# Windowed attention with a fused feed-forward: queries negated and normalised ahead of the scores, layer norm's factors moved into weights, the mask in quadrants, another order of the queues

## The chip, the core and the metric

One NeuronCore of a Trainium2 chip runs the whole program, from one launch. The metric is the device time of that launch in microseconds (us). The core has five engines with a queue each: PE (TensorE, matrix products), DVE (VectorE), ACT (ScalarE), POOL (GpSimd) and SP (which here only issues DMAs). An engine works through its own queue in order; semaphores make it wait for the others.

## What is computed

Eight sequences of 256 tokens with 128 features. A small dilated self-attention with 16 heads of 8 comes first, then a layer norm, then two layers of the following, and a last residual and norm:

```python
def _layer(x, wqkv, qs, ksc, wo, lg, lb, w1, b1, w2, b2):
    h = shift_token(x)
    q, k, v = split(h @ wqkv)                    # 8 heads of 64
    q = l2norm(q) * qs ; k = l2norm(k) * ksc
    q, k = rotary_xpos(q, k)
    o = local_attention(q, k, v)                 # scores * 8, windows of 64, one window back, softmax
    x = x + o @ wo
    h = shift_token(x)
    h = (h - mean) / sqrt(var + 1e-05) * lg + lb
    a, g = split(h @ w1 + b1)
    return x + (a * gelu(g)) @ w2 + b2
```

## The kernel before, in words

The two layers of eight sequences make 16 steps, n = 0 to 15; a sequence has two tiles, t = 0 and 1, of 128 tokens. Everything between the first attention and the end is software pipelined: each engine has a function `body(u, norm)`, which issues in a fixed, hand-written order pieces of four steps at once: u (projections and rotation), p = u - 1 (scores and softmax), o = u - 2 (second half of attention, output projection, layer norm) and f = u - 3 (feed-forward). `walk` runs `body` for u = 3 to 10 with norm = False and for u = 11 on with norm = True, where each turn also normalises and stores one finished sequence (`norm_statistics`, `norm_output`). A turn of `body` is called a step below. u = 16 to 18 drain the pipeline.

The pieces that the prediction names, with the engine and the tile they write:

- DVE: `rotate` (rot_c, rot_s) multiplies projections in PSUM by the rotary tables. `sum_squares` (ss, ssf) sums squares per head and puts a floor under them. `row_max` (smax, nbias) takes the row maximum of the scores and multiplies it by the scale sc8 to get the exponential's bias; `scale_of_q` (sc) makes that scale from the inverse norm of q. `gate` (wqkv_sb), `invert_sums`, `normalize_o` (o_sb), `copy_qT`, `copy_kT`, `copy_paT`, `add_attention` (x_parts), `statistics` (st, mv, ve), `normalize_h2` (h2n). `copy_h2T` (h2T) applies layer norm's factor and offset to the transposed activations, `round_h2T` and `rest_of_h2T` split them in a rounded part h2T_hi and a rest h2T_lo.
- POOL: `add_rotated` (qrot, krot), `normalize_k` (rnorm, a power of -0.5 on 128x16 numbers, then knorm), `reciprocal_deviation` (rstd), `add_bias` (mask, a reused tile).
- ACT: `exps` (probs, eight activations per tile), `squares_of`, `copy_pT`, `copy_oT`, `copy_v`, `gelu_of`, `round_hT` (hT_hi), and two table loads per step, for Gelu and Exp.
- PE: `transpose_q`, `transpose_k`, `transpose_o`, `transpose_p`, `transpose_h2`, `project`, `scores` (the mask is added by a product of the identity with the mask, two of 128x512, then 32 products of 64x64 blocks), `attend`, `project_o`, `ffn_up`, `ffn_down`.
- SP: copies between SBUF tiles, among them the shift by one token after `add_attention`, for which `statistics` waits (x_parts<-x_parts).

Ahead of the steady part DVE normalises the first attention's output in two groups, `a_normalize(0)` and `a_normalize(1)` (a_xn, ten instructions in the second), and POOL makes the rests of the weights (`w_lo`, `wqkv_lo`).

## Time and profile before

| what | value |
|---|---|
| median of 3 runs | 457.5 us (455.97 to 459.37) |
| profiled execution | 458.82 us, span 457.0 us |
| busy, share of the span | PE 85%, DVE 87%, ACT 70%, POOL 56% |
| mean granted TensorE clock | 0.942 |
| a step with norm = False (u = 9) | 21.70 us |
| a step with norm = True (u = 13) | 23.00 us |

Busy time of PE is from a model of a pipelined engine, so that a high share alone doesn't say that PE is at its limit; the times at which instructions start say more. The step is read as the distance of two starts of the same instruction, such as `row_max` of tile 0.

### The profile page before, as it was taken

To read this page: it belongs to the slowest core of one execution; us is meant where nothing else is said; L and a number is where in the kernel's file an instruction comes from. 1 tells how busy PE (TensorE), PEld (TensorE's weight loads), DVE (VectorE), ACT (ScalarE), POOL (GpSimd) and SP (SyncE) were. 2 spreads that over 40 slices of the span, in tenths; PEclk is the share of its full clock that TensorE was granted. 3 is DMA by queue.
4 is the path that set the end of the run, shared out by engine and by line. 5 is a ranking of instruction groups with operands and counts; after the bars stand their busy time and mean duration, and the time that the engine had idled before them with its cause. 6 is when DMAs were issued, how large, how long until landed. Compare 5 with 4: busy or idle time off the path is not lost.

```text
span 457.0 us, 12909 instructions
## 1 busy us (share of the span) xinstructions
PE 390.0 (85%) x4296; PEld 318.7 (70%) x4296; DVE 396.3 (87%) x916; ACT 318.2 (70%) x883; POOL 256.2 (56%) x201
## 2 busy tenths in 40 slices
PE   3998656949999999999999999897989898969854
PEld 1776544737878787878787878776868686857744
DVE  5798469998999999999999999998999999986653
ACT  2454345827888888887888888876787878777511
POOL 2422077786575757585857575666575757562110
PEclk9997677978999999999999999998999999989887
DMA  5521010022121111111111104120202020202000
GB/s 179 181 69 36 1 57 14 25 60 73 40 64 46 40 46 42 46 40 46 40 46 40 51 36 119 36 54 24 69 29 69 29 69 29 59 30 60 19 6 23
DMA packets 25417, 23.27 MB, mean 51 GB/s; under 512 B 9477, under 2 KB 18351, under 8 KB 25391
## 3 DMA queue, kind: packets, MB, share of 16 engines
q1 hardware_dynamic: 25391, 22.93, 16.8%
q8 instruction: 15, 0.25, 0.2%
q14 instruction: 11, 0.09, 0.1%
HBM read 4.92 MB, written 1.05 MB: 13 GB/s over the span
## 4 chain that ended last, share of the span: by engine, by line
PE 57%; DVE 22%; issue 10%; DMA 4%; SPq 3%; ACT 2%; DVEq 1%; POOL 0%; POOLq 0%; ACTq 0%
PE banks L649 10%; PE banks L798 8%; PE banks L771 5%; PE banks L730 5%; PE banks L747 5%; DVE h2n L1298 4%; DMA x_parts<-x_parts 4%; PE banks L706 3%; PE banks L669 3%; PE banks L709 2%; PE banks L811 2%; PE banks L695 2%; PE banks L600 2%; DVE rot_s L1191 2%; DVE ss L1200 2%
## 5 line engine op out<-in xcount | busy, mean ns | idle before, releaser
L940 ACT ACTIVATE probs<-banks,nbias,sc 128x128 f32<-128x128 f32 x256 | 113.3, 468 | 10.0 <-DVE nbias L1223 9.9
L497 POOL TENSOR_TENSOR rnorm<-ssf,minus_half 128x16 f32<-128x16 f32 x32 | 93.6, 2924 | 30.5 <-DVE ssf L1207 30.5
L489 POOL TENSOR_TENSOR qrot<-rot_c,rot_s 128x512 f32<-128x512 f32 x32 | 40.7, 1273 | 78.0 <-DVE rot_s L1191 78.0
L932 ACT ACTIVATE squares<-banks 128x512 f32<-128x512 f32 x64 | 38.4, 600 | 32.4 <-DVE rot_s L1191 32.0
L940 ACT ACTIVATION_READ_ACCUMULATOR probs<-banks,nbias,sc 128x1 f32 x256 | 55.4, 217 | 0.0
L649 PE MATMUL banks<-wqkv_hi,hT_hi 128*128 128x512 f32 (+1 forms) x96 | 44.6, 465 | 9.3 <-ACT squares L932 7.5
L1188 DVE TENSOR_TENSOR rot_c<-banks,rot_tab 128x512 f32<-128x512 f32 x64 | 44.0, 687 | 3.4 <-PE banks L649 2.4
L1191 DVE TENSOR_TENSOR rot_s<-banks,rot_tab 128x512 f32<-128x512 f32 x64 | 43.6, 681 | 0.0
L1219 DVE TENSOR_REDUCE smax<-banks 128x8 f32<-128x1024 f32 x32 | 38.6, 1206 | 2.9 <-PE banks L709 2.9
L489 POOL TENSOR_TENSOR krot<-rot_c,rot_s 128x512 f32<-128x512 f32 x32 | 41.1, 1284 | 0.0
L747 PEld LDWEIGHTS banks<-V,probsT 128*64 128x64 f32 x512 | 32.7, 137 | 10.9 <-issue 5.9
L730 PE MATMUL banks<-ident,probs 128*128 128x128 f32 x256 | 39.0, 286 | 0.9 <-ACT probs L940 0.9
L747 PE MATMUL banks<-V,probsT 128*64 128x64 f32 x512 | 37.9, 226 | 2.1 <-ACT probsT L981 2.1
L649 PE MATMUL banks<-wqkv_lo,hT_hi 128*128 128x512 f32 (+1 forms) x96 | 39.7, 414 | 0.0
L649 PE MATMUL banks<-wqkv_hi,hT_lo 128*128 128x512 f32 (+1 forms) x96 | 39.7, 413 | 0.0
L1200 DVE TENSOR_REDUCE ss<-squares 128x16 f32<-128x1024 f32 x32 | 38.6, 1207 | 1.0 <-ACT squares L932 0.7
L971 ACT ACTIVATE wqkv_sb<-banks,b_sb 114x256 f32<-114x256 f32 (+1 forms) x48 | 22.6, 474 | 22.1 <-PE banks L798 21.7
L988 ACT ACT_TABLE_LOAD x29 | 37.2, 1283 | 0.5
L771 PE MATMUL banks<-wo_sb,oT 128*128 128x128 f32 (+1 forms) x256 | 35.9, 285 | 0.8 <-DVE X L1331 0.6
L508 POOL TENSOR_TENSOR rstd<-ve,minus_half 128x2 f32<-128x2 f32 x16 | 11.2, 701 | 44.9 <-DVE ve L1291 44.9
L771 PEld LDWEIGHTS banks<-wo_sb,oT 128*128 128x128 f32 x256 | 34.0, 201 | 3.1 <-ACT oT L956 1.6
L709 PE MATMUL banks<-kT,qT 64*64 64x128 f32 x512 | 36.0, 280 | 0.0
(119 smaller groups left out, 1117.2 us busy)
## 6 DMA issues: line engine op xcount, KB each, us to landing
V<-V_next SPq DMA_DIRECT2D x32, 256.0 KB, 2.3
Vmix<-V_next SPq DMA_DIRECT2D x16, 128.0 KB, 2.4
Vmix<-V SPq DMA_DIRECT2D x16, 128.0 KB, 2.3
wqkv_sb<-in_L_ffn_wqkv_dram SPq DMA_DIRECT2D x2, 768.0 KB, 8.9
xs<-X SPq DMA_DIRECT2D x12, 128.0 KB, 2.0
out_dram<-wqkv_sb SPq DMA_DIRECT2D x8, 128.0 KB, 1.8
x_parts<-x_parts SPq DMA_DIRECT2D x16, 56.0 KB, 2.1
X<-in_L_ffn_w_dram SPq DMA_DIRECT2D x2, 341.0 KB, 4.3
```

The costliest lines, as they stand in the source:

```text
L489: nc.gpsimd.tensor_tensor((qrot, krot)[which][t][:, :], rot_c[t][:, which, :], rot_s[t][:, which, :], ALU.add).then_inc((s_qrot, s_krot)[w ...
L497: nc.gpsimd.tensor_tensor(rnorm[t][:, :], ssf[:, :], minus_half[:, :], ALU.pow).then_inc(s_rnorm[t], 1)
L649: last = nc.tensor.matmul(bank[:, :], h[:, P * t:P * t + P], w[:, bass.ds(layer(n), 1), which, :].rearrange("p o n -> p (o n)"), start=(i ...
L709: last = nc.tensor.matmul(bank[64:P, col:col + P], qT[t][dims, h // 2, 64:P], kT[dims, h // 2, P * t:P * t + P], start=False, stop=True, s ...
L730: last = nc.tensor.transpose(bank[:, P * j:P * j + P], probs[t][:, 4 * half + j, :], ident[:, :])
L747: nc.tensor.matmul(bank_o[64:P, cols], probsT[:, SLOT[h], 64:P], (V1 if t else V0)[:, cols], start=True, stop=True)
L771: last = nc.tensor.matmul(bank_o[:, 0:DIM], oT[:, j, :], wo_sb[:, bass.ds(layer(n), 1), j, :].rearrange("p o n -> p (o n)"), start=(j == 0 ...
L940: last = nc.scalar.activation(probs[t][:, h, :], bank_s[:, half, P * (h % 4):P * (h % 4) + P], ACT.Exp, bias=nbias[t][:, h:h + 1], scale=s ...
L1188: nc.vector.tensor_tensor(heads(rot_c[t][:, which, :]), heads(bank[:, :]), table[:, :, 2 * which, :].broadcast_to([P, HEADS, DH]), ALU.mult)
L1191: nc.vector.tensor_tensor(heads(rot_s[t][:, which, :]).rearrange(half, s=2), heads(bank[:, :]).rearrange(half, s=2)[:, :, ::-1, :], table[ ...
L1200: nc.vector.tensor_reduce(ss[:, :], squares[:, :, :].rearrange("p w (h d) -> p (w h) d", d=DH), AX.X, ALU.add).then_inc(s_ss[t], 1)
L1219: nc.vector.tensor_reduce(smax[t][:, :], bank_s[:, :, :].rearrange("p a (h j) -> p (a h) j", j=P), AX.X, ALU.max).then_inc(s_smax[t], 1)
```

## The change

- **Negated q.** The rotary tables for q have their sign turned, and the mask is +1e30. The scores then are the negatives, their row minimum (`row_min`, smin) is itself the bias, and the exponential has the constant scale -1. nbias, sc8 and `scale_of_q` are gone. The factor 8 goes into the squares (scale 8 ** -0.5).
- **q normalised on POOL.** `inverse_norms` (the power) and `normalize` for q and for k, in place, stand where `normalize_k` stood; `transpose_q` now waits for it. The floor under the squares is a reduction over pairs (ss has a second column with the floor).
- **Layer norm in the weights.** ACT scales w1 by the factor once, ahead of the steady part; PE makes the product of w1 with the offset once (twelve products with one column), and DVE adds it to b1 (`shift_biases`). `copy_h2T` is gone; `round_h2T` is ACT's, from PSUM; `rest_of_h2T` reads PSUM. The sum var + eps is POOL's (ve<-mv,eps).
- **Mask in quadrants.** One product with a single column, and four with 64x64 weights and 512 columns, in place of two of 128x512.
- **Fewer DMAs at the change of layer** (5 where there were 11), and 8 more at the start.
- **Another order** of all queues.

```diff
-                for half in range(2):
-                    nc.tensor.matmul(bank_s[:, half, :].rearrange("p (h j) -> p h j", h=4), ident_bf[:, :],
-                                     mask_bf[:, t, :].unsqueeze(1).broadcast_to([P, 4, P]),
-                                     start=True, stop=False, skip_group_check=True)
+                nc.tensor.matmul(bank_s[:, 0, 0:1], ident_bf[:, :], mask_bf[:, t, 0, 0:1],
+                                 start=True, stop=True, skip_group_check=True)
+                for q in range(2):
+                    for half in range(2):
+                        rows = slice(64 * half, 64 * half + 64)
+                        nc.tensor.matmul(bank_s[64 * q:64 * q + 64, half, :].rearrange("p (h j) -> p h j", h=4),
+                                         ident_bf[rows, rows],
+                                         mask_bf[rows, t, q, :].unsqueeze(1).broadcast_to([64, 4, P]),
+                                         start=True, stop=False, skip_group_check=True)
...
+            def inverse_norms(n, t):
+                pool.wait_ge(s_ssf[t], n + 1)
...
+                nc.gpsimd.tensor_tensor(rnorm[t][:, :], ssf[t][:, :], minus_half[:, :], ALU.pow).then_inc(s_rnorm[t], 1)
+
+            def normalize(n, t, which):
...
+                nc.gpsimd.tensor_tensor(x, x, rnorm[t][:, HEADS * which:HEADS * which + HEADS].unsqueeze(2).broadcast_to(
+                    [P, HEADS, DH]), ALU.mult).then_inc(done[t], 1)
...
-                nc.vector.tensor_reduce(smax[t][:, :], bank_s[:, :, :].rearrange("p a (h j) -> p (a h) j", j=P),
-                                        AX.X, ALU.max).then_inc(s_smax[t], 1)
-                dve.wait_ge(s_smax[t], n + 1)
-                dve.wait_ge(s_sc8[t], n + 1)
-                nc.vector.scalar_tensor_tensor(nbias[t][:, :], smax[t][:, :], -1.0, sc8[t][:, :],
-                                               ALU.mult, ALU.mult).then_inc(s_nbias[t], 1)
+                nc.vector.tensor_reduce(smin[t][:, :], bank_s[:, :, :].rearrange("p a (h j) -> p (a h) j", j=P),
+                                        AX.X, ALU.min).then_inc(s_smin[t], 1)
...
-                                                ACT.Exp, bias=nbias[t][:, h:h + 1], scale=sc8[t][:, h:h + 1],
+                                                ACT.Exp, bias=smin[t][:, h:h + 1], scale=-1.0,
...
+            def round_h2T(n):
+                act.wait_ge(s_h2T_ps, n + 1)
+                if exists(n - 1):
+                    act.wait_ge(s_w1_ps[2], n)
+                nc.scalar.activation(h2T_hi[:, :], bank_k[:, 0:SEQ], ACT.Copy).then_inc(s_h2T_hi, 1)
```

The order of DVE's queue in the repeated step (norm = False), from the statistics to the end. Before:

```order
L1291 TENSOR_TENSOR ve<-ve,mv 128x2
L1256 TENSOR_TENSOR o_sb<-banks,rsums 128x512
L1213 TENSOR_SCALAR sc_0<-rnorm 128x8
L1228 COPY qT<-banks 128x512
L1298 TENSOR_SCALAR h2n<-x_parts,mv,rstd 128x128 x2
L1234 COPY kT<-banks 128x4x128
L1200 TENSOR_REDUCE ss<-squares 128x16
L1207 TENSOR_SCALAR ssf<-ss 128x16
L1307 TENSOR_SCALAR h2T<-banks,ln_gb 128x256
L1240 COPY probsT<-banks 128x512
L1312 CAST h2T_hi<-h2T 128x256
```

And now, first the start of the step, then the rows from the statistics on:

```order
L1341 TENSOR_TENSOR h2T_lo<-banks,h2T_hi 128x256
L1362 SCALAR_TENSOR_TENSOR wqkv_sb<-banks,b_sb,wqkv_sb 114x256
L1280 REGISTER_ALU
L1283 RECIPROCAL rsums<-psums 128x8
L1260 TENSOR_REDUCE smin<-banks 128x8
```

```order
L1325 BN_AGGR mv<-st 128x2 x2
L1293 TENSOR_TENSOR o_sb<-banks,rsums 128x512
L1248 TENSOR_REDUCE ss<-squares 128x16
L1253 TENSOR_REDUCE ssf<-ss 128x16
L1333 TENSOR_SCALAR h2n<-x_parts,mv,rstd 128x128 x2
L1265 COPY qT<-banks 128x512
L1271 COPY kT<-banks 128x4x128
```

The squares of tile 1 are now summed ahead of h2n; h2T and h2T_hi have left; the rest h2T_lo and the first gate stand at the head of the step, ahead of the row minimum of tile 0, which headed it before.

POOL's queue in the same step, second half. Before:

```order
L508 TENSOR_TENSOR rstd<-ve,minus_half 128x2
L489 TENSOR_TENSOR qrot<-rot_c,rot_s 128x512
L519 REGISTER_ALU
L521 TENSOR_TENSOR mask<-x_parts,b_sb 128x256
L489 TENSOR_TENSOR krot<-rot_c,rot_s 128x512
L497 TENSOR_TENSOR rnorm<-ssf,minus_half 128x16
L502 TENSOR_TENSOR knorm<-krot,rnorm 128x512
```

Now:

```order
L530 TENSOR_TENSOR mask<-x_parts,b_sb 128x256
L514 REGISTER_ALU
L515 TENSOR_TENSOR ve<-mv,eps 128x2
L517 TENSOR_TENSOR rstd<-ve,minus_half 128x2
L500 TENSOR_TENSOR rnorm<-ssf,minus_half 128x16
L492 TENSOR_TENSOR qrot<-rot_c,rot_s 128x512
L508 TENSOR_TENSOR qrot<-qrot,rnorm 128x512
L492 TENSOR_TENSOR krot<-rot_c,rot_s 128x512
L508 TENSOR_TENSOR krot<-krot,rnorm 128x512
```

The power of tile 1 (rnorm) now follows rstd directly, and both sums and both products of tile 1 come behind it.

ACT's queue in the same step, its end. Before:

```order
L940 ACTIVATE probs,psums<-banks,nbias,sc_1 128x128 x8
L956 ACTIVATE oT<-banks 128x512
L987 REGISTER_ALU
L988 ACT_TABLE_LOAD
L988 ACTIVATE table_use<-minus_half 128x1
L991 REGISTER_ALU
L995 ACTIVATE hT_hi<-banks 64x256
```

Now the end of the step, and behind it the first row of the next step:

```order
L971 ACTIVATE probs,psums<-banks,smin 128x128 x4
L1028 REGISTER_ALU
L1032 ACTIVATE hT_hi<-banks 64x256
L1032 ACTIVATE hT_hi<-banks 64x255
L987 ACTIVATE oT<-banks 128x512
L971 ACTIVATE probs,psums<-banks,smin 128x128 x4
L1018 REGISTER_ALU
L1019 ACT_TABLE_LOAD
```

```order
L1025 ACTIVATE h2T_hi<-banks 128x256
L1002 ACTIVATE wqkv_sb<-banks,b_sb 114x256
L1007 REGISTER_ALU
L1012 ACTIVATE probsT<-banks 128x512
```

The copy oT now stands between the two halves of the exponentials, and h2T_hi behind the second half and a table load.

## Rows read from the trace of the kernel before

**Rows 1.** The page: busy us of each engine (share of the span) and instructions

```profile
PE 390.0 (85%) x4296; PEld 318.7 (70%) x4296; DVE 396.3 (87%) x916; ACT 318.2 (70%) x883; POOL 256.2 (56%) x201
```

**Rows 2.** Windows, two steps: length; PE, PEld, DVE, ACT, POOL busy (instructions); clock; DMA

```profile
250.20:271.90 21.70, 20.68 (x241) 17.34 (x241) 20.65 (x46) 18.58 (x54) 14.29 (x11) 1.00 0.15 46
342.83:365.83 23.00, 21.09 (x243) 17.43 (x242) 22.25 (x55) 18.36 (x53) 15.03 (x12) 1.00 0.16 48
```

**Rows 3.** Timeline of DVE, one step, and two later starts: start us, us, instruction

```profile
250.20 1.21 DVE L1219 TENSOR_REDUCE smax<-banks 128x8 f32<-128x1024 f32 x1
...
251.64 0.88 DVE L1324 SCALAR_TENSOR_TENSOR wqkv_sb<-banks,b_sb,wqkv_sb 114x256 f32<-114x256 f32 x2
...
264.43 0.69 DVE L1256 TENSOR_TENSOR o_sb<-banks,rsums 128x512 f32<-128x512 f32 x1
...
265.97 1.26 DVE L1298 TENSOR_SCALAR h2n<-x_parts,mv,rstd 128x128 f32<-128x128 f32 x2
...
269.10 0.54 DVE L1307 TENSOR_SCALAR h2T<-banks,ln_gb 128x256 f32<-128x256 f32 x1
...
270.16 0.28 DVE L1312 CAST h2T_hi<-h2T 128x256 fp32r<-128x256 f32 x1
...
271.90 1.21 DVE L1219 TENSOR_REDUCE smax<-banks 128x8 f32<-128x1024 f32 x1
...
294.18 1.22 DVE L1219 TENSOR_REDUCE smax<-banks 128x8 f32<-128x1024 f32 x1
```

**Rows 4.** The chain of waits in that step: start us, us, what

```profile
260.49 0.43 PE banks L695 x2
...
261.96 0.59 PE banks L730 x4
...
265.54 0.43 issue
...
266.46 0.77 DVE h2n L1298
267.28 0.44 PE banks L780 x2
```

**Rows 5.** Timeline of DVE during `a_normalize(1)`

```profile
91.88 0.34 DVE L1146 TENSOR_SCALAR a_xn<-a_x,a_mv,a_rstd 128x128 f32<-128x128 f32 x1
...
93.13 1.70 DVE L1146 TENSOR_SCALAR a_xn<-a_x,a_mv,a_rstd 128x128 f32<-128x128 f32 x1
```

**Rows 6.** Timeline of POOL during `a_normalize(1)`

```profile
89.07 2.94 POOL L497 TENSOR_TENSOR rnorm<-ssf,minus_half 128x16 f32<-128x16 f32 x1 [2.05 <-DVE ssf L1207]
...
93.09 1.66 POOL L555 TENSOR_TENSOR w_lo<-X,w_hi 128x682 fp32r<-128x682 f32 x1
```

**Rows 7.** Groups by line: busy us, mean ns of one, idle time before

```profile
L502 POOL TENSOR_TENSOR knorm<-krot,rnorm 128x512 f32<-128x512 f32 x32 | 33.4, 1043 | 2.5
L1213 DVE TENSOR_SCALAR sc<-rnorm 128x8 f32<-128x8 f32 x32 | 4.5, 142 | 0.4 <-POOL rnorm L497 0.4
L1291 DVE TENSOR_TENSOR ve<-ve,mv 128x2 f32<-128x2 f32 x16 | 2.6, 161 | 0.6
```

**Rows 8.** Timeline of ACT, end of the same step

```profile
263.85 0.45 ACT L940 ACTIVATE probs<-banks,nbias,sc 128x128 f32<-128x128 f32 x1
...
267.98 1.28 ACT L988 ACT_TABLE_LOAD   x1
...
269.38 0.75 ACT L995 ACTIVATE hT_hi<-banks 64x256 fp32r<-64x256 f32 x2
```

**Rows 9.** Timeline of DVE in a step with norm = True

```profile
330.81 0.28 DVE L1268 TENSOR_TENSOR x_parts<-banks,X 128x128 f32<-128x128 f32 x1
...
333.89 0.49 DVE L1283 BATCH_NORM_STATS2 st<-x_parts 128x6 f32<-128x128 f32 x2 [0.20 <-DMA x_parts<-x_parts]
```

**Rows 10.** Timeline at the end of the first attention, PE and DVE

```profile
50.75 0.69 PE L635 MATMUL banks<-ident,X 128*128 128x128 f32 x2
...
52.40 0.86 DVE L1277 TENSOR_TENSOR hT_lo<-banks,hT_hi 64x256 fp32r<-64x256 f32 x2 [5.55 <-ACT hT_hi L995]
```

More of the change, by code:

```diff
@@ L28 @@
 EPS = 1e-5
-MASKED = -1e30
+MASKED = 1e30
 NORM_FLOOR = 1e-24
@@ L100, in build @@
         minus_half = sb("minus_half", [P, 16])
+        eps = sb("eps", [P, TILES])
         table_use = sb("table_use", [P, 1])
@@ L141, in build @@
         squares = sb("squares", [P, 2, INNER])
-        ss = sb("ss", [P, 2 * HEADS])
-        ssf = sb("ssf", [P, 2 * HEADS])
+        ss = sb("ss", [P, 2 * HEADS, 2])
+        ssf = [sb(f"ssf{i}", [P, 2 * HEADS]) for i in range(2)]
         rnorm = [sb(f"rnorm{i}", [P, 2 * HEADS]) for i in range(2)]
@@ L621, in _ @@
             a_values(BATCH - 1)
+            pe.wait_ge(s_w1, 16 * DEPTH)
+            pe.wait_ge(s_ffnw, 16 * FFN_DMAS)
+            pe.wait_ge(s_ao9, BATCH)
+            for l in range(DEPTH):
+                for half in range(2):
+                    for c, (at, size) in enumerate(CHUNKS):
+                        col = SEQ + 6 * l + 3 * half + c
+                        last = nc.tensor.matmul(bank_o[0:size, col:col + 1],
+                                                w1_raw[:, l, half * HID + at:half * HID + at + size],
+                                                ln_gb[:, 1, l:l + 1], start=True, stop=True)
+            last.then_inc(s_b1_ps, 1)
             def transpose_h(n):
@@ L837, in body @@
                 if exists(p):
+                    transpose_q(p, 0)
                     transpose_k(p, 0)
+                if exists(o):
+                    project_o(o, 0)
                 if exists(f):
@@ L853, in body @@
                     attend(o, 1)
+                if exists(p):
+                    transpose_q(p, 1)
                 if exists(u):
@@ L931, in squares_of @@
                     act.wait_ge(s_ss[1], n)
-                nc.scalar.activation(squares[:, which, :], (bank_q, bank_k)[which][:, :], ACT.Square
-                                     ).then_inc(done[t], 1)
+                nc.scalar.activation(squares[:, which, :], (bank_q, bank_k)[which][:, :], ACT.Square,
+                                     scale=QK_SCALE ** -0.5).then_inc(done[t], 1)
             def exps(n, t, half):
-                act.wait_ge(s_nbias[t], n + 1)
+                act.wait_ge(s_smin[t], n + 1)
                 if half == 0 and exists(n - 1):
@@ L1178, in _ @@
             nc.vector.tensor_copy(ident_bf[:, :], ident[:, :]).then_inc(s_bf, 1)
-            nc.vector.tensor_copy(mask_bf[:, :, :], mask32[:, :, :]).then_inc(s_bf, 1)
+            for rows in (slice(0, 64), slice(64, P)):
+                for q in range(2):
+                    nc.vector.tensor_copy(mask_bf[rows, :, q, :], mask32[64 * q:64 * q + 64, :, :]).then_inc(s_bf, 1)
             def rotate(n, t, which):
@@ L1391, in body @@
                 if exists(p):
-                    scale_of_q(p, 1)
+                    row_min(p, 0)
+                if exists(f):
+                    gate(f, (1,))
+                    gate(f, (2,))
                 if exists(o):
@@ L1403, in body @@
                     sum_squares(u, 0)
+                    rotate(u, 1, 0)
+                if exists(p):
+                    invert_sums(p, 0)
+                if exists(o):
+                    add_attention(o, 1)
                 if norm:
@@ L1406, in body @@
                 if exists(u):
-                    rotate(u, 1, 0)
-                if exists(o):
-                    add_attention(o, 1)
-                if exists(u):
                     rotate(u, 1, 1)
                 if exists(p):
-                    invert_sums(p, 0)
-                    row_max(p, 1)
+                    row_min(p, 1)
                 if exists(o):
@@ L1419, in body @@
                 if exists(u):
-                    scale_of_q(u, 0)
-                    copy_qT(u)
+                    sum_squares(u, 1)
                 if exists(o):
```

219 lines of the change are left out of this document (106 added, 113 removed).

## The prediction, made blind

> **What bounds the kernel now.** I read the page's engine shares first: DVE 87%, PE 85% [rows 1], so two candidates. The windows then say that nothing is slow inside a step: the clock is at its higher level (1.00) and DMA at 0.15 [rows 2]. The distance of two `row_max` of tile 0 is the length of a step, 271.90 - 250.20 = 21.70 us [rows 3], and 23.00 with the output norm [rows 2]. DVE is busy 20.65 of the 21.70 and 22.25 of the 23.00. The chain of waits shows who ends last: it runs on PE, in program order, except for one piece, from 265.54 to 267.28, in which it runs over DVE's h2n to the transposes of h2 [rows 4]. In those 1.74 us PE still does four transposes of some 0.5, so it idles about 1.2, and its own work is 21.7 - 1.2 = 20.5 per step. Both engines are within 6% of their limit. The change must take work from both, and then the handovers decide.
>
> **DVE's work in a step.** The row maximum and its bias take 251.64 - 250.20 = 1.44 [rows 3]; a reduction of 1.21 without a dependent instruction behind it holds the queue about 1.13, so each of the two saves 0.31: 0.62. `scale_of_q` is 2 x 0.14 [rows 7], 0.25 as starts go. h2T and h2T_hi are 0.54 and 0.28 [rows 3], 0.66 together by the queue's starts. The sum var + eps, 0.16 [rows 7], saves 0.2 with its wait. The floor by a reduction costs what the floor cost (0 to 0.05). Sum 1.7. Then h2n: its two instructions take 1.26 [rows 3], while an instruction of the same form and size takes 0.34 in the start phase at 91.88 [rows 5], 0.26 as starts go. At 93.13 the same form took 1.70, beside a POOL instruction of 1.66 that began at 93.09 [rows 6]: it ends when POOL's instruction ends. The 0.34 ones ran beside POOL's power of 2.94, which began at 89.07 [rows 6], and were not held. Now `sum_squares` of tile 1 stands ahead of h2n, and its result starts just such a power on POOL; so I put h2n at 0.6 in place of 1.2. DVE's work falls to about 20.65 - 1.7 - 0.6 = 18.4.
>
> The Trainium skill (GPSIMD Engine Reference, section 8, Key points) says that GpSimd shares its SBUF interfaces with VectorE, with contention for instructions in a 2-port mode or with two SBUF inputs. It makes no exception for the power; by it h2n would be held too. That is the fifth case below.
>
> **PE's work.** The mask's two products take 0.43 twice per step [rows 4], 0.53 to the first product of scores. Four quadrant products are new here. The 32 products of scores on 64x64 quadrants fill 261.96 - 260.93 = 1.03, 0.032 each, where four full ones of the same columns take 0.59 [rows 4], so quadrants run about four at a time. Four at once cost as one mask product, 0.21, and the single column some 0.1: I take 0.33, a saving of 0.2 per tile, 0.4 per step. Bounds: 0.43 saved down to 0.35 lost (four in a row). PE's work becomes 20.1.
>
> **The handovers, walked once through a step.** T = 0 is where PE has issued `transpose_h`; all durations are the rows' and the starts between them.
> 1. `normalize_o` of tile 0 (0.69 [rows 3]) starts 0.2 before T, since it needs `attend`. PE now puts `transpose_o` ahead of `transpose_q`, which used to cover it: PE stalls until 0.5.
> 2. ACT did four exponentials of tile 1 since -0.85. Eight and oT took 267.98 - 263.85 = 4.13 [rows 8], so four take 1.75. Then hT_hi 0.75 [rows 8] and oT, done at 2.2. `project_o` waits 0.35 for it. h2n is ready at 2.3 and stalls nothing any more.
> 3. ACT: the other four until 3.95, table load and its use until 5.35 (269.38 - 267.98 = 1.40 [rows 8]), then h2T_hi 0.4 (half of hT_hi's 0.75 pair) until 5.75. PE holds `scores` of tile 0 until 4.0 and reaches `ffn_up` at 5.85, in time.
> 4. DVE has run its queue empty at 5.1, waits 0.7 for h2T_hi, then 1.15 for the first Gelu (7.4). Behind that gate stands `row_min` of tile 0. DVE has over 2 us to spare (18.4 against 20.8), so this costs nothing yet.
> 5. From there rotations, squares and projections meet without a gap over 0.2. `statistics` waits for the shift: 333.89 - 330.81 = 3.08 after `add_attention` [rows 9], while DVE now has only 2.3 to 2.4 of work between: 0.5 more of waiting, on DVE alone.
> 6. POOL: it gains two products of q at 1.04 [rows 7] and a small sum; 14.3 busy [rows 2] becomes 16.7. q of tile 0 is ready 1.3 to 2 us before its transposes, rstd about when h2n wants it. It hides, with 0.3 to spare at rstd.
>
> PE ends the step at 19.7 + 1.1 of stalls = 20.8. The step falls from 21.7 to 20.8, **0.9 us**. The bounds are PE's work without a stall, 20.1, and 21.4 (each of the stalls doubled by half). There are 8 such steps (u = 3 to 10): 7.2 us.
>
> With the output norm DVE has 1.4 more ahead of `row_min` of tile 1, inside the circle from that minimum over ACT's exponentials, table load and h2T_hi, `ffn_up`, Gelu and DVE's queue back to it: 6.6 + 1.4 + 12.0 = 20.0 without and 21.4 with it. With PE's waits I get 22.0 against 23.0: **1.0 us** in 5 steps (u = 11 to 15), 5 us. Bounds 0.4 and 2.0.
>
> **The start.** PE has twelve small products more between the last `attend` of the first attention and `transpose_h`, at 50.75 [rows 10]. DVE idles there 5.55 for hT_hi, and everything behind (hT_lo at 52.40) follows it. Twelve weight loads of some 0.11 to 0.22 and the wait for ACT's copy give 2.0 (1.6 to 3.0) lost. DVE then gains 0.9 there (squares of tile 1 fill a wait for q's transposes). `a_normalize(1)` took 7.0 for ten instructions, six of 0.34 beside the power and four held by POOL [rows 5, 6]. Now copies stand between the squares and it, as long as the power takes; behind the power POOL has four instructions where it had one. So nine are held, by POOL instructions of 1.04 to 1.66, some 10.7 in all: 3.7 lost (0 to 4.3). The biases, one of which was held there as well, and the rest of the step's savings bring 2.0 in u = 1 and 2. Start in all: 2.0 + 3.7 - 0.9 - 2.0 = 2.8 lost.
>
> **The rest.** Six DMA issues fewer at the change of layer take away the 0.6 that the step u = 10 was longer (294.18 - 271.90 = 22.28 [rows 3] against 21.70). The drain brings about 1 by the same small savings (0 to 2). Eight DMA issues more at the start end long before w1 is wanted: nothing.
>
> Sum: 7.2 + 5.0 + 0.6 + 1.0 - 2.8 = 11.0. Against the profiled execution's 458.8 that is 447.8, and the median of the runs lies 1.3 below that execution: **447**.
>
> **The rivals.**
> - *Both engines come near their work*: the stalls of 1. and 2. fade because DVE, with 2 us to spare, runs ahead. Step 20.1, with norm 21.0: 8 x 1.6 + 5 x 2.0 = 22.8, and with the rest 21.6 gained: 436. For it: DVE's spare time. Against: both stalls hang on `attend`, which DVE can't pass.
> - *The gain is eaten*: steps fall by only 0.3 and 0.5 (the mask saves nothing and `ffn_up` waits for h2T_hi): 2.4 + 2.5 + 1.6 - 2.8 = 3.7 gained: 454.
> - *Slower, a new circle of waits.* The head of DVE's queue now waits for ACT (h2T_hi, Gelu), ACT for `row_min` of tile 1 and DVE for all of it. The circle is 20.0 and 21.4 with nothing between; it decides above 21.7 and 23.0. If its nine handovers each cost 0.25 more than the 0.05 to 0.2 that I put, it is 22.2 and 23.6: 4 + 3 lost, and 2.8 - 1.6 for the rest: 8.2, so 466. Against: the rows show handovers of that small size (h2n ends at 267.23, PE starts at 267.28).
> - *The power holds h2n too.* h2n would end at 6.0 rather than 2.3, and `copy_kT` and `scores` of tile 0 come 3 later: 13 x 3 lost, 486. Against it are the six instructions of 0.34 beside the power [rows 5, 6].
> - *The change doesn't do what it says* needs no chance: the rows of the order show the instructions gone.
>
> **How the numbers follow.** A measurement here tells about 1% from no change. The forecast gets 0.56 (its own range 441 to 453), both engines near their work 0.21, the gain eaten 0.13, the circle 0.07, the held h2n 0.03. Faster by over 1% is below 452.9: nearly all of the first two, 0.75. Within 1%: 0.16, from the third and the rim of the first. Slower: 0.09. The range of 8 in 10 goes from 436 to 456: it leaves out the two slow cases and the rim of the second.
>
> **What would show it.** In the profile after: `row_min` of tile 0 every 20.8 us, and 22.0 with the norm; h2n near 0.6 for two, beside POOL's power; DVE idle about 2 us per step at its first gate and at h2T_lo; PE idle 0.5 ahead of `transpose_o`; the mask's five products within 0.35; `a_normalize(1)` over 9 us long. It would be wrong most of all if DVE's wait for Gelu passed 3 us, or if the stalls of PE weren't there.

## The result, and the profile after

The changed kernel takes 442.49 us (median of 4 runs, 441.83 to 443.87), the kernel before 457.5 us (455.97 to 459.37). A fourth run of the kernel before took 463.86 us, in the slower state in which some executions of any kernel run, and stays out of the comparison. The ratio is 0.967, with a 95% interval of 0.962 to 0.973: 15 us less (16.1 between the spans of the two profiled executions), where 11 had been forecast (447, range 436 to 456). Direction and range were right, the size was a quarter to a third too small.

The page after, for [rows 1]:

```profile
span 440.9 us, 13154 instructions
PE 378.3 (86%) x4416; PEld 315.9 (72%) x4416; DVE 363.0 (82%) x811; ACT 297.5 (67%) x901; POOL 291.9 (66%) x249
```

One step without and one with the output norm, for [rows 2], with the same columns:

```profile
227.40:248.07 20.67, 20.09 (x249) 17.37 (x248) 18.20 (x39) 17.16 (x55) 16.53 (x14) 1.00 0.15 48
333.60:355.70 22.10, 20.56 (x249) 17.48 (x248) 20.01 (x48) 17.03 (x55) 17.19 (x15) 1.00 0.16 50
```

A step has fallen from 21.70 to 20.67 us and from 23.00 to 22.10. DVE's work went from 20.65 to 18.20. PE is now busy for 20.09 of 20.67, so what used to be two engines near their limit looks like one. The clock and the DMA share are as before.

The starts of `row_max` and `row_min` of tile 0 cut both spans into the same pieces:

| piece | before | after | saved | forecast |
|---|---|---|---|---|
| start, to the `row_min` of u = 3 | 119.83 | 123.22 | -3.4 | -2.8 |
| u = 3 to 10 (no norm) | 174.35 | 166.2 | 8.1 | 7.8 |
| u = 11 to 15 (norm) | 118.97 | 109.5 | 9.5 | 5.0 |
| drain, to the end of the span | 43.85 | 42.0 | 1.8 | 1.0 |

In the second line 1.6 us come from the step u = 10 (22.28 to 20.67; the 0.6 by which it was longer is gone, as forecast) and only 0.3 from u = 3 (21.83 to 21.50).

Only the third line is far off. Its five steps took 25.23, 23.42, 23.00, 22.96 and 24.36 before, and 22.09, 22.10, 22.10, 22.10 and 21.07 after. The usual saving is 0.9 to 1.3, and the steps u = 11 and u = 15 bring 3.1 and 3.3. In the kernel before, VectorE's statistics waited there for the shift by one token. DVE, the wait in brackets:

```profile
310.46 0.49 DVE L1283 BATCH_NORM_STATS2 st<-x_parts 128x6 f32<-128x128 f32 x2 [1.92 <-DMA x_parts<-x_parts]
...
404.04 0.49 DVE L1283 BATCH_NORM_STATS2 st<-x_parts 128x6 f32<-128x128 f32 x2 [1.70 <-DMA x_parts<-x_parts]
```

In [rows 9], one step later, that wait was 0.20. The DMA view of 306 to 312 us of the kernel before (queues with packets, MB and share; then issues with KB and us to landing) shows what ran beside it:

```profile
q8 instruction: 1, 0.02, 1.4%
q14 instruction: 1, 0.01, 0.6%
...
x_parts<-x_parts SPq DMA_DIRECT2D x1, 7.5 KB, 3.8
```

Two transfers of instructions begin at 308.1 us, one of 16 KB (q8) and one of 8 KB (q14), and the shift's last piece, issued at 306.67, lands after 3.8 us. In the step after it (330 to 336 us) no such transfer runs and the same row reads 2.0. At 401.9 us, in the step u = 15, one of 16 KB begins, and the piece takes 3.5. By the waits (1.92 and 1.70 where the other steps have 0.20) these two meetings cost 1.7 and 1.5 us, together 3.2 of the 4.5 that the third line is off.

The changed kernel isn't free of them. In its step u = 11 the same two transfers begin at 298.6 and 299.5 us, and the piece issued at 299.38 lands after 2.0: the larger one had only 0.2 us left. But one of 16 KB begins together with the piece at 133.2 us, in u = 3, where the piece takes 3.1, the statistics wait 1.53 and the step lasts 21.50, and another during a piece at 407.0 us, in the drain (3.2). So another order moves the meetings. The coincidence holds each time; it was not produced on purpose.

What the prediction wanted to see of a step. PE's timeline:

```profile
236.28 0.17 PE L718 MATMUL banks<-mask_bf,ident_bf 128*128 128x1 bf16 x1
236.37 0.41 PE L723 MATMUL banks<-mask_bf,ident_bf 64*64 64x512 bf16 x4
236.61 0.27 PE L735 MATMUL banks<-kT,qT 64*64 64x128 f32 x2
...
241.07 0.66 PE L791 MATMUL banks<-ident,o_sb 128*128 128x128 f32 x4 [0.48 <-DVE o_sb L1293]
```

The five products of the mask are through 0.33 after the first starts (forecast 0.33), and PE stalls 0.48 ahead of `transpose_o` (forecast 0.5). DVE's timeline of the same step, and POOL's power beside h2n:

```profile
242.28 0.59 DVE L1333 TENSOR_SCALAR h2n<-x_parts,mv,rstd 128x128 f32<-128x128 f32 x2
...
245.81 0.43 DVE L1341 TENSOR_TENSOR h2T_lo<-banks,h2T_hi 128x256 fp32r<-128x256 f32 x1
247.56 0.48 DVE L1362 SCALAR_TENSOR_TENSOR wqkv_sb<-banks,b_sb,wqkv_sb 114x256 f32<-114x256 f32 x1 [1.33 <-ACT wqkv_sb L1002]
```

```profile
242.44 2.93 POOL L500 TENSOR_TENSOR rnorm<-ssf,minus_half 128x16 f32<-128x16 f32 x1 [0.60 <-DVE ssf L1253]
```

h2n takes 0.59 for two where it took 1.26 [rows 3]. The first gate waits 1.33 for Gelu (forecast 1.15), while h2T_lo waits for nothing (forecast 0.7). The prediction names one row nowhere, the group of the exponentials:

```profile
L971 ACT ACTIVATE probs<-banks,smin 128x128 f32<-128x128 f32 x256 | 90.3, 374 | 10.1 <-DVE smin L1260 10.0
```

In the kernel before it reads:

```profile
L940 ACT ACTIVATE probs<-banks,nbias,sc 128x128 f32<-128x128 f32 x256 | 113.3, 468 | 10.0 <-DVE nbias L1223 9.9
```

Each is 94 ns shorter, 16 of them per step: 1.5 us of ACT.

At the start, `a_normalize(1)` takes from 92.82 to 103.52, 10.7 us as forecast. Two of its ten rows, and the POOL rows that end with them:

```profile
97.84 1.66 DVE L1185 TENSOR_SCALAR a_xn<-a_y,a_mv,a_rstd 128x128 f32<-128x128 f32 x1
99.42 1.66 DVE L1185 TENSOR_SCALAR a_xn<-a_x,a_mv,a_rstd 128x128 f32<-128x128 f32 x1
```

```profile
97.80 1.62 POOL L566 TENSOR_TENSOR w_lo<-X,w_hi 128x682 fp32r<-128x682 f32 x1
99.38 1.61 POOL L566 TENSOR_TENSOR w_next_lo<-X,w_next_hi 128x682 fp32r<-128x682 f32 x1
```

And hT_lo, 52.40 in [rows 10], now comes at 54.92, behind the twelve products (24 instructions in the trace): 2.5 later, forecast 2.0. (One execution can differ by more than 1 us here: the kernel before, profiled again, has 50.97.)

```profile
50.31 3.11 PE L641 MATMUL banks<-ln_gb,X 128*114 128x1 f32 x24 [0.47 <-ACT a_o L939]
...
54.92 0.85 DVE L1314 TENSOR_TENSOR hT_lo<-banks,hT_hi 64x256 fp32r<-64x256 f32 x2 [7.48 <-ACT hT_hi L1032]
```

### The profile page after: what moved, and what is told of

It is laid out like the page before. It is cut to its first block, busy times and chain, and to the rows that moved or that the text cites. A ratio compares the mean times of both kernels' runs of the same rounds, so it can differ in the third digit from the quotient of the medians.

```text
span 440.9 us, 13154 instructions
## 1 busy us (share of the span) xinstructions
PE 378.3 (86%) x4416; PEld 315.9 (72%) x4416; DVE 363.0 (82%) x811; ACT 297.5 (67%) x901; POOL 291.9 (66%) x249
## 4 chain that ended last, share of the span: by engine, by line
PE 44%; DVE 12%; issue 10%; POOL 6%; DMA 2%; SPq 1%; ACT 1%; DVEq 1%; POOLq 0%; ACTq 0%
PE banks L672 9%; PE banks L827 6%; PE banks L776 5%; PE banks L800 5%; PE banks L759 4%; PE banks L791 3%; PE banks L692 2%; PE banks L840 2%; DVE ss L1248 2%; POOL rnorm L500 2%; PE banks L735 2%; DVE rot_s L1234 2%; DMA x_parts<-x_parts 2%; PE banks L707 2%; DVE o_sb L1293 1%
## 5 line engine op out<-in xcount | busy, mean ns | idle before, releaser
L971 ACT ACTIVATE probs<-banks,smin 128x128 f32<-128x128 f32 x256 | 90.3, 374 | 10.1 <-DVE smin L1260 10.0
L971 ACT ACTIVATION_READ_ACCUMULATOR probs<-banks,smin 128x1 f32 x256 | 55.1, 215 | 0.0
L1012 ACT ACTIVATE probsT<-banks 128x512 f32<-128x512 f32 x48 | 28.9, 602 | 28.9 <-PE banks L759 28.9
L1362 DVE SCALAR_TENSOR_TENSOR wqkv_sb<-banks,b_sb,wqkv_sb 114x256 f32<-114x256 f32 (+1 forms) x48 | 21.8, 478 | 23.4 <-ACT wqkv_sb L1002 23.4
L759 PE MATMUL banks<-ident,probs 128*128 128x128 f32 x256 | 40.2, 280 | 0.0
L1260 DVE TENSOR_REDUCE smin<-banks 128x8 f32<-128x1024 f32 x32 | 38.3, 1195 | 0.3 <-PE banks L738 0.2
L800 PEld LDWEIGHTS banks<-wo_sb,oT 128*128 128x128 f32 x256 | 32.2, 192 | 6.2 <-issue 2.4
```

What stands on the lines that cost most here:

```text
L759: last = nc.tensor.transpose(bank[:, P * j:P * j + P], probs[t][:, 4 * half + j, :], ident[:, :])
L800: last = nc.tensor.matmul(bank_o[:, 0:DIM], oT[:, j, :], wo_sb[:, bass.ds(layer(n), 1), j, :].rearrange("p o n -> p (o n)"), start=(j == 0 ...
L971: last = nc.scalar.activation(probs[t][:, h, :], bank_s[:, half, P * (h % 4):P * (h % 4) + P], ACT.Exp, bias=smin[t][:, h:h + 1], scale=-1 ...
L1260: nc.vector.tensor_reduce(smin[t][:, :], bank_s[:, :, :].rearrange("p a (h j) -> p (a h) j", j=P), AX.X, ALU.min).then_inc(s_smin[t], 1)
```

## Experiments

Each of them edits the changed kernel (442.49 us; span 440.9; steps 20.67 and 22.10), but for the one that runs the kernel before again. Ratios are to the kernel before, which took 458.3 to 459.1 us (medians) on the same chips; the changed kernel's own is 0.967. "Steps" are the distances of two `row_min` of tile 0, without and with the norm.

### What the parts are worth

**The constant scale.** `e_scale` only reads the exponential's -1 from memory:

```diff
+            nc.vector.memset(minus_one[:, :], -1.0)
-   bias=smin[t][:, h:h + 1], scale=-1.0,
+   bias=smin[t][:, h:h + 1], scale=minus_one[:, 0:1],
```

> The kernel after with the exponential's scale -1 read from SBUF, one number per partition, in place of a constant; the result is the same. In the trace of after an exponential takes 374 ns, before 468. Theory: the scale operand costs 90 ns each, 1.4 us per step on ScalarE, and 0.3 to 0.5 of it reaches TensorE (oT 0.35 later, h2T_hi 0.7 later) or the circle: 13 x 0.4 = 5 longer, 447.5. Rival, ScalarE's spare time takes it all: 442.5. Rival, the 90 ns come from the bias's source and not from the scale: 374 stays.

Measured: 451.53 us (450.78 to 454.37), ratio 0.986 (0.977 to 0.995). Steps 21.40 and 22.46.

```profile
L972 ACT ACTIVATE probs<-banks,smin,minus_one 128x128 f32<-128x128 f32 x256 | 114.2, 470 | 10.0 <-DVE smin L1262 10.0
```

The exponentials are back at 470 ns, and 9 us of the 15 are gone (the thirteen steps hold 7.1 of them): the part that the prediction doesn't mention is worth more than half of the gain. The Trainium skill (ScalarE: Activation LUTs, What ACT_TABLE_LOAD costs) states that each pointer operand of 128x1 adds about 93 ns to an ACTIVATE; the runs here agree, with 96 ns (470 against 374) for a scale from memory. It could have been counted ahead of the run: the diff shows the scale change from an operand to a constant.

**The mask.** `e_mask` has the two products of 128x512 back.

```diff
-                nc.tensor.matmul(bank_s[:, 0, 0:1], ident_bf[:, :], mask_bf[:, t, 0, 0:1], ...
-                for q in range(2): for half in range(2): (four products of 64x64 weights, 512 columns)
+                for half in range(2):
+                    nc.tensor.matmul(bank_s[:, half, :]..., ident_bf[:, :], mask_bf[:, t, :]...)
```

> The kernel after with the mask added as before (two full products of 128x512 per tile in place of one column and four quadrants); all else as after. Theory, TensorE ends last in the steps without the output norm and a circle through VectorE ends last in those with it: the steps of 20.67 us become 20.67 + 2 x 0.2 = 21.07, those of 22.10 stay within 0.1; 8 x 0.4 = 3.2 us longer in all, 446. Rival, VectorE ends last everywhere: no step changes, 442.5. Rival, TensorE everywhere: all 13 steps 0.4 longer, 448.

Measured: 444.75 us (442.39 to 446.8), ratio 0.971 (0.964 to 0.977), not to be told from the changed kernel by the total; the steps tell it, 20.97 and 22.10. The first scores start 0.53 after the mask does, where they started 0.33 after it. So 0.4 us per step of PE's work are worth 0.30 without the norm and nothing with it.

**h2n beside the power or beside a sum.** `e_pool` puts POOL's sum of q ahead of the power of tile 1, which lets h2n meet the sum.

```diff
-                    inverse_norms(u, 1)
                     add_rotated(u, 1, 0)
+                    inverse_norms(u, 1)
```

> The kernel after with the sum for q of tile 1 ahead of the power of tile 1 on GpSimd, so that h2n runs beside a sum of 128x512 and no longer beside the power. Theory: h2n's two instructions take 1.1 to 1.3 us again in place of 0.6; kT comes 0.6 later and TensorE's scores of tile 0 some 0.3: 13 x 0.3 = 4 us longer, 446.5. Rival, h2n was short for another reason than the power beside it: 0.6 stays and so does 442.5.

Measured: 450.28 us (446.49 to 452.11), ratio 0.979 (0.970 to 0.989). Steps 21.20 and 22.27. POOL, then DVE:

```profile
247.50 1.27 POOL L492 TENSOR_TENSOR qrot<-rot_c,rot_s 128x512 f32<-128x512 f32 x1
```

```profile
247.97 1.15 DVE L1333 TENSOR_SCALAR h2n<-x_parts,mv,rstd 128x128 f32<-128x128 f32 x2
```

h2n begins within the sum and is twice as long. This edit also makes the power later, so that its price is that of both. It is some 6 us, from the steps and the drain, and not 8: in the profiled execution the first `row_min` comes 3.3 late (80.81 against 77.50), and hT_lo is 3.4 late already (58.31 against 54.92), ahead of the first of the moved instructions. The Trainium skill (GPSIMD Engine Reference, 8. Key points) makes no exception of the power when it tells of the interfaces that GpSimd shares with VectorE; the rows do, 0.59 beside the power against 1.15 beside the sum.

### The start

`e_setup` moves the twelve products behind the first `transpose_h`; `e_anorm` moves `a_normalize(1)` in front of the copies, beside the power.

```diff
-            (products of ln_gb and w1, ahead of the walk)
             for u in range(-1, FULL):
                 body(u, False)
+                if u == -1: (the same products)
```

> The kernel after with the product of w1 and layer norm's offset (twelve products with one column, 3.11 us in the trace of after) moved behind the first transpose of the stream on TensorE, where it waited 1.9 us for hT_lo. Theory, these products stand on the path of the start: hT_lo comes 2.5 to 3 us earlier (54.92 to about 52), and so does everything behind: 439.7. Rival, later waits of the start (a_normalize, GpSimd) swallow it: under 1 us.

```diff
                 if exists(u):
                     sum_squares(u, 1)
+                if isinstance(u, int) and u == 1:
+                    a_normalize(1)
...
             body(1, False)
-            a_normalize(1)
```

> The kernel after with a_normalize(1) moved ahead of the copies of qT and kT in step u = 1, directly behind the sum of squares of tile 1, so that its ten instructions run beside GpSimd's power. Theory of the shared access: a power of 128x16 holds nothing, sums and products of 128x512 hold each VectorE instruction of this form until they end; the ten then take 10 x 0.26 = 2.6 us in place of 10.6, while the copies and the transposes behind them come 2.6 later: row_min of tile 0 of step 2 comes 5 to 8 us earlier than 103.55; 436. Rival, the long a_xn instructions have another cause (their input, or their place): they stay 1.0 to 1.7 each, the time stays at 442.5.

Measured: `e_setup` 438.14 us (437.21 to 440.11), ratio 0.957 (0.948 to 0.965); `e_anorm` 438.54 us (437.78 to 442.31), ratio 0.959 (0.949 to 0.968). The steps stay at 20.67 and 22.10. hT_lo comes at 51.76 in `e_setup`, and of the ten instructions of `a_normalize(1)` in `e_anorm` the last reads

```profile
91.09 0.34 DVE L1185 TENSOR_SCALAR a_xn<-a_x,a_mv,a_rstd 128x128 f32<-128x128 f32 x1
```

All ten take 0.34: 2.65 us in place of 10.7. `row_min` of u = 2 is 9 us earlier (94.46 against 103.55; 1.0 of it is there at the first `row_min`, ahead of the edit), but the step behind it lasts 24.15 in place of 19.67, so some 4 are left.

Profiled executions differ in the start whatever is edited: hT_lo comes between 53.58 and 58.31 in the nine kernels that have the products in their old place, and at 51.76 to 52.05 in the three that have moved them. In `e_setup` 1.0 of the 4.3 us stands ahead of the edit already (`a_normalize(0)` begins at 37.30 in place of 38.26). The products are thereby worth 3 to 4.3 us, more than the 2.0 that was put. The other term, 3.7 for `a_normalize(1)`, isn't measured by itself: the edit takes off 8.1, more than the 3.7 that the change had added, and gains 4.

### What bounds a step now

The prediction's circle ran over ACT's exponentials, the table load, h2T_hi, `ffn_up` and Gelu to the first gate. Three edits probe it. `e_gate` puts the row minimum ahead of the gate, `e_torder` fills PE's stall with `transpose_q`, `e_bias` puts a second, dependent instruction behind the row minimum.

```diff
-                    gate(f, (0,))
                 ...
                     row_min(p, 0)
+                    gate(f, (0,))
                     gate(f, (1,))
```

> The kernel after with the first gate of the feed-forward moved behind the row minimum of tile 0 on VectorE's queue, so that its 1.32 us of waiting for the Gelu is filled by the minimum (1.1 us). Theory of the circle: the steps with the norm fall by 0.8 to 1.1, from 22.10 to about 21.1, where TensorE takes over; those without it stay at 20.67: 5 x 1.0 = 5 us shorter, 437.5. Rival, the wait is idle time of an engine that isn't the bound in either kind: nothing, 442.5. Rival, TensorE's projections wait for the later gate: up to 0.3 longer per step, 446.

```diff
+                    transpose_q(p, 0)
                     transpose_o(o, 0)
-                    transpose_q(p, 0)
                     transpose_k(p, 0)
```

> The kernel after with transpose_q ahead of transpose_o at the head of TensorE's step, as in the kernel before. Theory as the prediction had it, the 0.48 us of waiting for o_sb is a stall that these four transposes would cover: 0.44 less per step without the norm, 20.25, 3.5 us shorter in all. Rival: the chain attend, o_sb, transpose_o, copy to oT, project_o holds TensorE anyway; transpose_o then starts no earlier, project_o waits 0.4 longer, and the step stays at 20.67 within 0.1, 442.5.

```diff
                                         AX.X, ALU.min).then_inc(s_smin[t], 1)
+                dve.wait_ge(s_smin[t], n + 1)
+                nc.vector.scalar_tensor_tensor(nbias[t][:, :], smin[t][:, :], 1.0, ones[:, :],
+                                               ALU.mult, ALU.mult).then_inc(s_nbias[t], 1)
-   bias=smin[t][:, h:h + 1]
+   bias=nbias[t][:, h:h + 1]
```

> The kernel after with a dependent second instruction behind each row minimum (the minimum times one), from which the exponentials take their bias, as the kernel before had it; the result is the same. VectorE has 0.62 us more per step. Theory, TensorE ends last without the norm: 20.67 stays within 0.1 (the 0.31 behind tile 1's minimum lies in the 0.48 of waiting for the shift's DMA, the other in the 0.39 of waiting for the projection); with the norm 22.10 becomes 22.7: 5 x 0.6 = 3 us longer, 445.5. Rival, VectorE is the bound everywhere: 13 x 0.6 = 8 longer, 450.5.

Measured: `e_gate` 443.64 us (442.59 to 444.07), ratio 0.966 (0.961 to 0.972), steps 20.67 and 22.10; `e_torder` 442.43 us (441.59 to 447.24), ratio 0.968 (0.960 to 0.975), steps 20.66 and 22.10; `e_bias` 447.23 us (446.84 to 449.14), ratio 0.976 (0.970 to 0.982), steps 21.04 and 22.12. DVE in `e_gate`:

```profile
227.60 1.06 DVE L1362 SCALAR_TENSOR_TENSOR wqkv_sb<-banks,b_sb,wqkv_sb 114x256 f32<-114x256 f32 x2 [0.37 <-ACT wqkv_sb L1002]
228.81 0.69 DVE L1293 TENSOR_TENSOR o_sb<-banks,rsums 128x512 f32<-128x512 f32 x1 [0.15 <-PE banks L779]
230.21 0.69 DVE L1231 TENSOR_TENSOR rot_c<-banks,rot_tab 128x512 f32<-128x512 f32 x1 [0.70 <-PE banks L672]
```

The wait for Gelu shrinks from 1.33 to 0.37, and the time comes back a few instructions later as a wait for PE's projection. Neither the first gate nor the 0.48 of PE's stall is worth anything.

**The short step.** `e_torder` shows what its rival expected: PE no longer waits for o_sb, and waits for oT instead. Its chain of waits, and the same two instructions in the changed kernel:

```profile
239.92 0.61 ACT oT L988
240.52 0.18 issue
240.71 1.15 PE banks L800 x8
```

```profile
241.91 0.60 ACT L987 ACTIVATE oT<-banks 128x512 f32<-128x512 f32 x1
242.70 1.15 PE L800 MATMUL banks<-wo_sb,oT 128*128 x8
```

In both, `project_o` starts 0.2 after oT is ready and 15.30 after the `row_min` of tile 0 (225.41 to 240.71, 227.40 to 242.70). ACT works without a gap up to this copy, from that of the last projection at 239.25 over four exponentials and hT_hi. So the short step runs over PE from `project_o` over `scores`, `ffn_up`, `attend` and the projections, and then over ACT's queue up to oT. The numbers of two other edits fit. In `e_scale` `project_o` starts 3.82 after the copy of the projection (242.96 to 246.78) in place of 3.45, and h2T_lo, which there waits 0.61 for h2T_hi, 3.47 after `project_o` in place of 3.11: 0.37 and 0.36 are its 0.73. In `e_mask` the time from `project_o` to `ffn_up` grows from 3.36 to 3.62, while the copy of the projection stands 11.90 after `row_min` in place of 11.85: only the mask of tile 0 lies on the path.

`e_bias` went against its expectation: it costs 0.37 in the short steps and 0.02 in the long ones. Its added row:

```profile
229.15 1.17 DVE L1263 TENSOR_REDUCE smin<-banks 128x8 f32<-128x1024 f32 x1
230.36 0.98 DVE L1266 SCALAR_TENSOR_TENSOR nbias<-smin,ones 128x8 f32<-128x8 f32 x1
```

Eight numbers per partition take 0.98 there (their median is 0.22), held beside POOL's product of k, which in POOL's timeline begins at 230.27 and takes 1.04. The second gate stands behind it on DVE, and PE's projection of k waits for that gate, since it writes the bank that the gate reads. PE in `e_bias`:

```profile
231.49 0.40 PE L674 MATMUL banks<-wqkv_hi,hT_lo 128*128 x1
231.98 0.50 PE L674 MATMUL banks<-wqkv_hi,hT_hi 128*128 x1
```

Between these two starts lie 0.49, in the changed kernel 0.23 (229.74 and 229.97). From the transposes behind them on PE is 0.37 late, which is the whole cost. The shift is not its reason: the statistics wait for it 0.26 there, and 0.48 in the changed kernel, the first row here. The chain of waits of the changed kernel runs through these statistics, from DVE's aggregates to PE's transposes:

```profile
239.47 0.49 DVE L1320 BATCH_NORM_STATS2 st<-x_parts 128x6 f32<-128x128 f32 x2 [0.48 <-DMA x_parts<-x_parts]
```

```profile
240.09 0.15 DVE mv L1325
240.24 0.09 issue
240.33 0.70 DVE o_sb L1293
241.03 0.04 issue
241.07 0.66 PE banks L791 x4
```

But behind these transposes PE gets to `project_o` no sooner than oT is ready, and where the chain doesn't run through them (`e_torder`) the step is the same. Two paths end within 0.1 us of each other there, and the profile names one.

**The long step.** In it DVE waits 1.32 for the first gate and 0.21 for PE's projection, and PE waits 0.27 for DVE's h2T_lo:

```profile
336.37 0.69 DVE L1231 TENSOR_TENSOR rot_c<-banks,rot_tab 128x512 f32<-128x512 f32 x1 [0.21 <-PE banks L672]
...
353.92 0.37 PE L827 MATMUL banks<-h2T_lo,w_hi 128*114 128x256 f32 x1 [0.27 <-DVE h2T_lo L1341]
```

From the first rotation to h2T_lo (353.45) DVE's queue runs 17.1 us with waits of 0.15 at most; from there the way back goes over PE, `ffn_up`, `attend` and the projection. The gates and the `row_min` of tile 0 lie beside PE's part, which is why neither `e_gate` nor the first added instruction of `e_bias` changes this step (the second took 0.17 there, about what o_sb waits behind it). DVE's part holds 1.35 us of norm statistics between the rotations of tile 1. `e_norm` moves them ahead of the next step's gate, where DVE waits for Gelu anyway. With it the loop bounds change: the output norm begins one step later, at u = 12, and ends one turn later. The part of the edit that moves the statistics:

```diff
                     rest_of_h2T(f)
+                if norm:
+                    norm_statistics(b)          # b is one step behind
+                if exists(f):
                     gate(f, (0,))
...
-                if norm:
-                    norm_statistics(b)
                 if exists(u):
                     rotate(u, 1, 1)
```

> The changed kernel, with the final norm's statistics on VectorE (six instructions, 1.35 us) taken out from between rotate(0 of tile 1) and rotate(1 of tile 1) and put ahead of the next step's first gate, where VectorE waits 1.32 us for Gelu. Theory: in the steps with the norm the circle runs from TensorE's project over VectorE's queue up to the last rotation and the row minimum, and all of the 22.10 us over 20.67 is this queue; a step with the norm then lasts 20.7 to 21.0 us, and the kernel takes 5 times 1.1 to 1.4 = 5.5 to 7 us less, near 436 us. Rival: the steps with the norm are held by the transfer that shifts h2 and by the table loads after it, not by VectorE's queue: they stay over 21.8 us and the kernel gains under 1.5 us.

Measured: 443.45 us (441.1 to 446.41), ratio 0.967 (0.958 to 0.976), no gain. The steps u = 12 to 14, with the norm, take 23.05, 22.89 and 22.98, thus 0.9 longer; u = 11, now without it, takes 20.92, u = 15 20.49, and the drain is 2.0 shorter. The first theory missed. The rival's numbers hold (over 21.8, a gain under 1.5), but not its reason: the shift is waited for 0.48 and POOL's rstd as long, while PE waits 1.37 for DVE's h2T_lo. PE's row, then DVE's, which tell where the time went:

```profile
353.91 0.37 PE L828 MATMUL banks<-h2T_lo,w_hi 128*114 128x256 f32 x1 [1.37 <-DVE h2T_lo L1342]
```

```profile
351.04 1.57 DVE L1399 TENSOR_SCALAR wqkv_sb<-wqkv_sb,f_mv,f_rstd 128x128 f32<-128x128 f32 x2
...
353.77 1.46 DVE L1380 TENSOR_TENSOR wqkv_sb<-X 128x256 f32 x1
```

In the changed kernel these two are

```profile
342.87 0.43 DVE L1379 TENSOR_TENSOR wqkv_sb<-X 128x256 f32 x1
...
352.01 0.60 DVE L1398 TENSOR_SCALAR wqkv_sb<-wqkv_sb,f_mv,f_rstd 128x128 f32<-128x128 f32 x2
```

The move put the sum beside POOL's sum of k, and it made everything in front of `norm_output` earlier, so that this fell out of the power and into POOL's sum of q (351.24 in POOL's timeline). The pair and the sum cost 1.0 more each: the moved 1.35 was paid back with interest. The last experiment moves `norm_output` back beside the power.

`e_best` joins `e_setup`, `e_anorm` and `e_norm`; `e_best2` is `e_best` and

```diff
                     normalize_h2(o)
+                if norm:
+                    norm_output(b)
                 if exists(u):
                     copy_qT(u)
...
-                if norm:
-                    norm_output(b)
```

> The changed kernel with three places changed at once: the setup products of layer norm's factors behind the first transpose of step -1, a_normalize(1) beside GpSimd's power, and the final norm's statistics ahead of the next step's first gate. Theory that the three lie on different stretches and add up: -4.3 (measured alone) -4.0 (measured alone), of which some 1 is lost because the fast start runs into the same wait twice, and what the third gives alone (5.5 to 7): 428 to 431 us. Rival, the two at the start pay for the same wait, so that only one of them counts: 432 to 435 us.

> As e_best (434.24 us; setup products behind the first transpose, a_normalize(1) beside the power, final norm's statistics ahead of the first gate), with one more move: norm_output, two VectorE instructions that took 1.57 us beside GpSimd's sum of q at 351.0 in e_norm and 0.60 beside its power in the changed kernel, now stands right behind normalize_h2, beside the power. Theory: the steps with the norm are bound by VectorE's queue, and what e_norm gained by the place of the statistics it paid back in the 1.0 us of norm_output and the 1.0 us that the first sum of the statistics waited beside the product of k; so norm_output takes 0.60 for two again, h2T_lo comes 1 us earlier, and a step with the norm lasts 21.8 to 22.1 us instead of 22.9 to 23.0: 3 to 4.5 us off e_best, 430 to 431.5 us. Rival: these steps hang on TensorE's or ScalarE's side of the circle (ffn_up, Gelu, attend) and not on the queue: they stay at 22.8 or more, and the time within 1 us of e_best.

Measured: `e_best` 434.24 us (433.4 to 435.16), ratio 0.945 (0.938 to 0.952); `e_best2` 430.54 us (429.05 to 432.48), ratio 0.937 (0.930 to 0.944). The two places of the start add up (442.5 - 4.3 - 4.0 = 434.2), and `e_norm`'s edit brings nothing there either; the time lies in the rival's range (432 to 435), but for another reason: the two at the start do add up, the third is worth nothing. In `e_best2` the steps u = 12 to 14 last 21.98, 21.78 and 21.79 (`e_best`: 23.06, 22.88, 22.97), the first theory's numbers:

```profile
339.63 0.60 DVE L1335 TENSOR_SCALAR h2n<-x_parts,mv,rstd 128x128 f32<-128x128 f32 x2 [0.49 <-POOL rstd L518]
340.15 0.60 DVE L1400 TENSOR_SCALAR wqkv_sb<-wqkv_sb,f_mv,f_rstd 128x128 f32<-128x128 f32 x2
...
344.00 1.17 DVE L1381 TENSOR_TENSOR wqkv_sb<-X 128x256 f32 x1
```

One move of two instructions of 0.3 us takes 1.1 us off a step. The long step is bound by DVE's queue, and the length of that queue depends on what POOL does beside each instruction. `e_best2` is the fastest version, 28 us below the kernel before and 12 below the changed one.

### Whether the long steps of before repeat

> The kernel before, profiled once more. In its first trace two of the steps with the final norm, the ones from 342.8 us and from 413 us on, lasted 25.23 and 24.36 us where their neighbours lasted 23.0, and in both the DMA of x_parts that shifts h2 took over 3.5 us instead of 2.0. First theory, an accident of that execution: all steps with the norm last 22.9 to 23.5 us here and the span is some 2 to 4 us shorter, so part of the surplus over the forecast is no gain of the change. Second theory, a property of the program (another transfer runs there at that time): the same two steps are again over 24 us.

The starts in that text are wrong: the two steps are those from 294.2 and 388.8 us on. Measured: one execution, 458.02 us, span 456.2. Steps from u = 11: 25.13, 23.44, 22.99, 22.96, 24.39. The second theory holds: the same two steps are long again, and in each a transfer of instructions runs again (at 307 and 401 us) beside a shift whose last piece lands after 3.7 and 3.5 us. It is a property of that program, so the 3.2 us are a real part of the gain.

## Why the prediction was right, and where only by luck

- **DVE's savings and h2n: right.** DVE is busy 18.20 (forecast 18.4), h2n 0.59 for two (0.6). The rows that decided it were six instructions of 0.34 beside a power [rows 5, 6]; `e_pool` shows the other side.
- **PE's work and the mask: right.** 0.33 for the mask, PE busy 20.09 (20.1), and `e_mask` moves the step by 0.30 of the 0.4.
- **The step of 20.8: the right number, but two errors cancel.** The walk (steps 2 and 3) kept the exponentials at the old duration. With that duration, measured, the step is 21.40 and not 20.8 (`e_scale`), and 22.46 and not 22.0 with the norm. So the walk put the handovers 0.6 and 0.5 too low and missed that ACT loses 1.5 us of work, worth 0.73 and 0.36. The term of the sum for the exponentials was missing. The walk's own waits on ACT come out in `e_scale`: 0.48 for oT (forecast 0.35) and 0.61 for h2T_hi (0.7).
- **The stall of step 1: there (0.48), but worth nothing**, by `e_torder`, since oT is ready no sooner. The step was counted as PE's time plus stalls (19.7 + 1.1), where PE's work had been put at 20.1 and the walk names only 0.5 and 0.35 of stalls; the 20.8 doesn't follow from the recorded terms. Nor do rows stand beside the 6.6 and 12.0 of the circle.
- **The circle over Gelu (step 4 and the long steps): the wrong path.** Its wait is real (1.33), and `e_gate` removes most of it for nothing. What holds the long step is DVE's queue from the first rotation to h2T_lo (`e_norm` and `e_best2`), what holds the short one runs over PE and then over ACT's exponentials to oT (`e_torder`, `e_scale`).
- **Statistics' wait (step 5): right**, 0.48 against 0.5, and on DVE alone as it said: the profile's chain runs through it, but the step is the same where the chain doesn't.
- **The start: -3.4 against -2.8.** `a_normalize(1)` at 10.7 was right (eight of ten were held, not nine). The products of the setup were put at 2.0 and are worth 3 to 4.3. What made up for it isn't shown; the exponentials did not, since from the first `row_min` to that of u = 3 `e_scale` takes 45.8 and the changed kernel 45.7.
- **Steps with the norm: mis-sized, 9.5 against 5.0.** 3.2 us are the meetings of the shift with transfers of instructions, which the sum took for the steady step of 23.0 since only that step was measured. About 0.8 more is the last step (21.07), in which DVE's queue has no hT_lo of a next sequence; that this is the reason was not tested.
- **The drain:** 1.8 against 1.0, within its bounds.

## What to carry to other kernels

Read every operand in the diff: one that turns from memory to a constant is a saving on each instruction, and 256 of them were worth 9 us here. Price a VectorE instruction by what GpSimd does beside it, and recount all neighbours after a move, since the move itself shifts them against GpSimd. And measure every repetition of a loop before one is taken for all: two steps of thirteen held 3.2 of the 5.1 us by which the forecast fell short of the profiled executions. Where two paths end almost together, the chain of waits names one; only an edit that takes a wait away tells whether it counts.

## What the runs showed of the hardware

- An activation of 128x128 takes 374 ns with a constant scale and 470 with a scale from memory; the bias was in memory in both.
- The instructions of VectorE looked at here, all from SBUF to SBUF, are held beside GpSimd's sums and products and run to about their end: 0.34 becomes 1.06 to 1.66 in `a_normalize(1)` (two of ten, begun just before GpSimd's next instruction, keep 0.34), 0.43 becomes 1.46 for the sum of the output norm, 0.22 becomes 0.98 for eight numbers. GpSimd's power on 128x16, 2.9 us long, holds none of them (0.34 ten times in a row).
- A small transfer between SBUF tiles (7.5 KB) takes 2.0 us, and 3.1 to 3.8 us when a transfer of instructions of 16 KB begins with it or while it is under way, in all six such meetings in the two executions of the kernel before and in that of the changed one. One of 8 KB alone does nothing (2.0 for the piece at 131.1 us before and for that at 421.1 after).
- Four products on 64x64 quadrants with 512 columns each start within 0.01 us of each other, and the next product starts 0.24 after the first of them (236.37 to 236.61); one product of 128x512 takes 0.22 in `e_mask`.
